# Four buffers for x, two for each kind of store, products behind their own chunk's transposes, feed-forward columns between the compression products

### What is the reference?

```
mod = silu(c) @ wmod                    # six sections: sa, ca, ga, sb, cb, gb
h = layernorm(x) * (1 + ca) + sa
q = rmsnorm(rope(h @ Wq_c @ Wq_up));  k = rmsnorm(rope(h @ Wk));  v = h @ Wv
ck = rmsnorm(h.reshape(b, t / 16, 16 * 512) @ W_comp)       # one compressed key per 16 tokens
attn = window attention(q, k, v) + attention over ck(q, ck), 16 heads, each with a sink
x = x + ga * ((attn @ Wg) @ Wo)         # ga, gb: magnitude at least 0.25
h = layernorm(x) * (1 + cb) + sb
x = x + gb * (down(silu(gate(h)) * up(h)))                  # quantised weights
```

### Which lines change?

- x has four buffers, two in `arena` and two (`x_late`) in the place that the ring `go_raw` takes later. All of x is requested without a wait, ahead of W_comp, one half of the rows by SyncE's queue and the other by ScalarE's.
- q, k and v have two buffers each for their stores.
- TensorE does transposes, q product and key and value product of one chunk, then the next chunk; each of the four groups of transposes releases its own step on ScalarE.
- VectorE normalises chunks 1 and 2 ahead of its q and k work on chunk 0. The low parts of v and the stores come later in the order of their engines.
- The columns of the feed-forward sections come between compression products 11 and 12 and behind product 15, and not ahead of them all; their sections are loaded into `mod_two` once a gate row is done. The second gate row comes four compression products earlier.
- Zeros and the constants `kons` are transferred after the last chunk.

```diff
-    xs = arena[:, 0:TWO].rearrange("p (s t c) -> p s t c", s=2, t=CHUNK)
+    x_soon = arena[:, 0:TWO].rearrange("p (s t c) -> p s t c", s=2, t=CHUNK)
+    xs = x_soon[:, 0], x_soon[:, 1], x_late[:, 0], x_late[:, 1]
...
     def load_go(sp, n):
         if n >= 4:
             sp.wait_ge(go_lo, n - 3)
+        else:
+            sp.wait_ge(hT_mm, KC * (3 + n // 2))
...
         sp.dma_start(raw_qkv[:], W_qkv).then_inc(w_in, 16)
-        load_x(1)
+        for c in range(1, CHUNKS):
+            load_x(sp, c, 0)
         for piece in range(PIECES_COMP // 2):
             load_comp(piece)
-        load_x(2)
         sp.wait_ge(mod_mm, 1)
         for piece in range(PIECES_COMP // 2, PIECES_COMP):
             load_comp(piece)
-        load_x(3)
+        sp.wait_ge(hT_mm, KC * 2)
+        sp.dma_start(mod_two[:, 0], wmod[:, 2]).then_inc(w_in, 16)
+        sp.dma_start(mod_two[:, 1], wmod[:, 5]).then_inc(mod_in, 16)
         for n in range(4):
             load_go(sp, n)
-        for n in range(2):
-            sp.dma_start(mod_cols[:, n], wmod[:, 3 + n]).then_inc(cols_in, 16)
-        sp.wait_ge(hT_mm, CHUNKS - 1)
-        sp.dma_start(mod_two[:, 0], wmod[:, 2]).then_inc(w_in, 16)
-        sp.wait_ge(hT_mm, CHUNKS)
-        sp.dma_start(mod_two[:, 1], wmod[:, 5]).then_inc(mod_in, 16)
...
+        for n in range(2):
+            sp.wait_ge(gate_mm, n + 1)
+            sp.dma_start(mod_two[:, n], wmod[:, 3 + n]).then_inc(cols_in[n], 16)
...
     def scalar(act):
...
             act.dma_start(sinkb[half_rows(h)], sink[h].partition_broadcast(R)).then_inc(small_in, 16)
+        for c in range(1, CHUNKS):
+            load_x(act, c, 1)
...
         def channels(c, b):
-            act.wait_ge(hT_mm, c + 1)
             for k in range(KC):
+                act.wait_ge(hT_mm, KC * c + k + 1)
...
     def vector(dve):
...
+        normal(1)
+        normal(2)
+        query_key(0)
+        normal(3)
+        value(0, 0)
+        for c in range(1, CHUNKS):
+            if c >= 2:
+                key(c - 2)
+            query_key(c)
+            if c < CHUNKS - 1:
+                value(c, c // (CHUNKS // BATCH))
...
     def tensor(pe):
...
         transpose(0)
         query(0)
-        transpose(1)
         pe.wait_ge(mod_done, 2)
         key_value(0)
-        for i in range(2, CHUNKS + 1):
-            if i < CHUNKS:
-                transpose(i)
-            query(i - 1)
-            key_value(i - 1)
-            key(i - 2)
+        for c in range(1, CHUNKS):
+            transpose(c)
+            query(c)
+            key_value(c)
+            key(c - 1)
...
-        pe.wait_ge(h_done, KC * CHUNKS)
-        pe.wait_ge(cols_in, 2 * 16)
-        for n in range(2):
-            columns(n, mod_cols[:, n]).then_inc(cols_mm, 1)
         for m in range(M):
             comp(m)
-            if m == LAST_KEY - 1:
+            if m == 3:
                 pe.wait_ge(q_lo, CHUNKS)
                 gate_rows(0, w_in, 32)
-            elif m == LAST_KEY:
+            elif m == 7:
+                gate_rows(1, mod_in, 16 * BATCH + 16)
                 key(CHUNKS - 1)
-            elif m == M - 5:
-                gate_rows(1, mod_in, 16 * BATCH + 16)
+            elif m == 11:
+                pe.wait_ge(cols_in[0], 16)
+                columns(0, mod_two[:, 0]).then_inc(cols_mm, 1)
+        pe.wait_ge(cols_in[1], 16)
+        columns(1, mod_two[:, 1]).then_inc(cols_mm, 1)
         fold_step(0)
```

More of the change, by code:

```diff
@@ L252, in projection_buffers @@
     made = {}
-    for part in (under_fold, under_wup, under_ga, beside_go, under_raw_up, beyond):
+    for part in (under_fold, under_wup, under_ga, under_go_raw, under_go, under_raw_up, beyond):
         for name, (shape, dt) in part.items():
@@ L270, in front_programs @@
     TWO = 2 * KC * C
-    xs = arena[:, 0:TWO].rearrange("p (s t c) -> p s t c", s=2, t=CHUNK)
+    x_soon = arena[:, 0:TWO].rearrange("p (s t c) -> p s t c", s=2, t=CHUNK)
+    xs = x_soon[:, 0], x_soon[:, 1], x_late[:, 0], x_late[:, 1]
     silu_rows = arena[:, TWO:TWO + KC * P].rearrange("p (k n) -> p k n", k=KC)
     mod_two = arena[:, 0:TWO].rearrange("p (n k c) -> p n k c", n=2, k=KC)
-    mod_cols = own["mod_cols"]
+    q_out, v_out, k_out = ((own[name + "_even"], own[name + "_odd"]) for name in "qvk")
     gates, sign, mag = rows4[:, 0:2], rows4[:, 2], rows4[:, 3]
@@ L278, in front_programs @@
         "table_in", "rope_in", "mod_in", "w_in", "small_in", "late_in"))
-    x_even, x_odd = sem("x_even"), sem("x_odd")
+    x_in = [sem(f"x_in{c}") for c in range(CHUNKS)]
     comp_in = [sem(f"comp_in{r}") for r in range(PIECES_COMP)]
     ring_in = [sem(f"ring_in{r}") for r in range(4)]
-    shift_in, scale_in, cols_in = map(sem, ("shift_in", "scale_in", "cols_in"))
+    shift_in, scale_in = map(sem, ("shift_in", "scale_in"))
+    cols_in = [sem(f"cols_in{n}") for n in range(2)]
     zeroed, csil_done, mod_mm, mod_done = map(sem, ("zeroed", "csil_done", "mod_mm", "mod_done"))
@@ L311, in stored @@
         sp.wait_ge(zero_stored, 16 * (2 * BATCH + 2))
-        sp.wait_ge(q_stored, 16 * CHUNKS)
-        sp.wait_ge(v_stored, 2 * 16 * CHUNKS)
-        sp.wait_ge(k_stored, 16 * CHUNKS)
+        for slot in range(2):
+            sp.wait_ge(q_stored[slot], 16 * CHUNKS // 2)
+            sp.wait_ge(v_stored[slot], 2 * 16 * CHUNKS // 2)
+            sp.wait_ge(k_stored[slot], 16 * CHUNKS // 2)
     def sync(sp):
[L317 to L325, removed]
         def load_comp(piece):
@@ L357, in sync, with load_x @@
             load_go(sp, n)
-        sp.wait_ge(v_stored, 2 * 16 * CHUNKS)
+        sp.wait_ge(v_stored[0], 2 * 16 * CHUNKS // 2)
         sp.dma_start(raw_up[:], Wq_up).then_inc(late_in, 16)
+        for n in range(2):
+            sp.wait_ge(gate_mm, n + 1)
+            sp.dma_start(mod_two[:, n], wmod[:, 3 + n]).then_inc(cols_in[n], 16)
         for n in range(6, STEPS - HG):
             load_go(sp, n)
+    def load_x(queue, c, half):
+        for t in range(CHUNK):
+            queue.dma_start(xs[c][half_rows(half), t], token_rows(x_tok, c * CHUNK + t, half)).then_inc(x_in[c], 16)
     def scalar(act):
-        for t in range(CHUNK):
-            act.dma_start(xs[half_rows(1), 0, t], token_rows(x_tok, t, 1)).then_inc(x_even, 16)
+        load_x(act, 0, 1)
         act.wait_ge(mod_in, 16 * BATCH)
@@ L417, in store_value, with key @@
                 act.dma_start(v_parts[kind][first * P:(first + CHUNK) * P].rearrange("(t p) b n -> p t (b n)", p=P),
-                              v_out[:, :, kind].rearrange("p t b n -> p t (b n)").bitcast(F32)).then_inc(v_stored, 16)
+                              v_out[c % 2][:, :, kind].rearrange("p t b n -> p t (b n)").bitcast(F32)).then_inc(v_stored[c % 2], 16)
+        def key(c):
+            slot = c % 2
+            act.wait_ge(kT_mm, c + 1)
+            if c >= 2:
+                act.wait_ge(k_stored[slot], 16 * (c // 2))
+            act.activation(k_out[slot][:, 0], bank[7][:].rearrange("p (t n) -> p t n", t=CHUNK),
+                           ACT.Copy, scale=kqw[:, 0:1]).then_inc(k_hi, 1)
         def store_key(c, b):
@@ L422, in store_key @@
             act.dma_start(k_parts[:, :, (c * CHUNK + b + 1) * P:((c + 1) * CHUNK + b + 1) * P],
[L423 to L430, removed]
+                          k_out[c % 2][:].rearrange("p a t n -> p a (t n)").bitcast(F32)).then_inc(k_stored[c % 2], 16)
         def go_high(n):
@@ L448, in scalar @@
         act.wait_ge(zeroed, 2)
-        for i in range(CHUNKS + 1):
-            if i < CHUNKS:
-                channels(i, i // (CHUNKS // BATCH))
-            if i == 0:
+        batch = lambda c: c // (CHUNKS // BATCH)
+        for c in range(CHUNKS):
+            channels(c, batch(c))
+            if c == 0:
                 act.dma_start(rope_all[:], table[:, K_ROPE:K_ROPE + TPB * P]).then_inc(rope_in, 16)
[L454 to L458, removed]
                 act.wait_ge(sink_steps, 1)
                 act.activation(sink_e[:], sink_e[:], ACT.Exp).then_inc(sink_steps, 1)
-            if i >= 1:
-                query_key_value(i - 1, (i - 1) // (CHUNKS // BATCH))
-            if i >= 2:
-                key(i - 2)
[L465 to L471, removed]
+            if c >= 1:
+                value_parts(c - 1, batch(c - 1))
+                store_value(c - 1)
+            if c >= 2:
+                key(c - 2)
+                store_key(c - 2, batch(c - 2))
+            query(c)
+            key_value(c, batch(c))
+        go_high(0)
+        value_parts(CHUNKS - 1, BATCH - 1)
+        store_value(CHUNKS - 1)
+        key(CHUNKS - 2)
+        store_key(CHUNKS - 2, BATCH - 1)
+        act.dma_start(kons[:], table[:, 0:K_PERSIST]).then_inc(rope_in, 16)
+        for b in range(BATCH):
+            first = b * (TPB + 1) * P
+            act.dma_start(k_parts[:, :, first:first + P], zeros[:].bitcast(F32)).then_inc(zero_stored, 16)
+            act.dma_start(v_parts[0][first:first + P], zeros[:].bitcast(F32)).then_inc(zero_stored, 16)
```

(67 more changed lines are left out.)

88 lines of the change are left out of this document (45 added, 43 removed).

### Where does the old version spend its time?

How to read it: one execution, slowest core, us unless ns; L and a number is a source line. 1 busy time by engine, 2 the same in 40 slices (tenths; PEclk the granted TensorE clock), 3 DMA queues, 4 the chain that set the end, 5 groups by cost and what they waited for, 6 DMA issues and landing times. The chain is left out here.

```text
span 930.0 us, 16449 instructions
## 1 busy us (share of the span) xinstructions
PE 879.2 (95%) x4974; PEld 747.2 (80%) x4974; DVE 639.0 (69%) x1223; ACT 556.7 (60%) x1537; POOL 551.9 (59%) x751
## 2 busy tenths in 40 slices
PE   7799999799999999998999999999699999999996
PEld 7578887688888888887888888888577788888885
DVE  3534566898899899999998999898756433332313
ACT  2344155788888878877888888886355424324221
POOL 0234002789999999998999999997243222232222
PEclk9898999999999999999999999999999999999999
DMA  9987256114233241251332312513070020110101
GB/s 297 372 327 240 100 170 230 32 47 154 61 104 102 74 140 46 66 170 55 102 92 77 135 50 68 194 39 125 16 302 1 1 91 1 45 46 1 46 1 47
DMA packets 62643, 99.17 MB, mean 107 GB/s; under 512 B 15728, under 2 KB 43888, under 8 KB 59120
## 3 DMA queue, kind: packets, MB, share of 16 engines
q1 hardware_dynamic: 50128, 70.03, 23.0%
q10 hardware_dynamic: 12448, 28.24, 8.6%
HBM read 80.55 MB, written 26.35 MB: 115 GB/s over the span
## 5 line engine op out<-in xcount | busy, mean ns | idle before, releaser
L998 PE MATMUL banks<-fold,aoT 128*128 128x512 f32 x768 | 204.5, 402 | 2.2 <-DVE aoT L1234 2.2
L1825 POOL TENSOR_TENSOR gus<-arena,gus 128x512 fp32r<-128x512 f32 x43 | 65.1, 1513 | 176.9 <-ACT gus L1727 176.9
L998 PEld LDWEIGHTS banks<-fold,aoT 128*128 128x128 f32 x768 | 136.0, 190 | 25.3 <-DVE aoT L1234 2.5
L1791 DVE SCALAR_TENSOR_TENSOR arena<-banks,sg,arena 128x512 f32<-128x512 f32 x44 | 33.1, 752 | 128.6 <-ACT arena L1722 128.6
L1391 POOL TENSOR_TENSOR both<-pp,kons 64x512 fp32r<-64x512 f32 x64 | 104.5, 1633 | 0.2 <-ACT pp L1149 0.2
L998 PE MATMUL banks<-k_st,qT 128*128 128x256 f32 (+6 forms) x768 | 103.1, 283 | 0.0
L1722 ACT ACTIVATE arena<-banks,sg 128x512 f32<-128x512 f32 x44 | 30.4, 691 | 120.1 <-PE banks L1681 120.1
L998 PEld LDWEIGHTS banks<-k_st,qT 128*128 128x128 f32 x768 | 92.3, 190 | 0.5 <-DVE qT L1279 0.5
L1643 PE MATMUL banks<-w_hi,gus 128*128 128x512 f32 x352 | 87.2, 390 | 1.9 <-DVE gus L1796 1.1
L1681 PE MATMUL banks<-hT_even,w_hi 128*128 128x512 f32 x338 | 82.0, 393 | 6.3 <-issue 3.4
L1681 PE MATMUL banks<-hT_odd,w_hi 128*128 128x512 f32 x352 | 83.8, 390 | 0.0
(11 more groups left out here) (189 smaller groups left out, 1965.3 us busy)
## 6 DMA issues: line engine op xcount, KB each, us to landing
arena<-in_wq_blocks ACTq DMA_DIRECT2D x8, 1056.0 KB, 4.7
wq_words<-in_wq_blocks ACTq DMA_DIRECT2D x8, 1056.0 KB, 7.7
w_lo<-wq_words SPq DMA_DIRECT2D x11, 768.0 KB, 8.4
go_raw<-in_w_go SPq DMA_DIRECT2D x16, 512.0 KB, 5.6
k_st<-k_parts SPq DMA_DIRECT2D x32, 192.0 KB, 2.8
comp_raw<-in_w_comp SPq DMA_DIRECT2D x4, 1024.0 KB, 13.2
v_st<-v_parts SPq DMA_DIRECT2D x32, 128.0 KB, 2.1
x_t<-in_L_attn_h SPq DMA_DIRECT2D x32, 128.0 KB, 2.6
```

The source lines that it names most:

```text
L998: last = pe.matmul(out, lhs[a], rhs[b], start=start and q == 0 and u == 0, stop=stop and q == n - 1 and u == 2)
L1791: dve.scalar_tensor_tensor(gu[:, n % 2], GU[2 * (n % 2) + 1][:], sg[:, 1, h:h + 1], gu[:, n % 2], ALU.mult, ALU.mult).then_inc(gued, 1)
L1825: pool.tensor_tensor(gus[:, n % 2, 1], gu[:, n % 2], gus[:, n % 2, 0].bitcast(F32), ALU.subtract).then_inc(gu_lo, 1)
```

### What were the times without the change?

| | before |
|---|---|
| median of 3 runs | 934.12 us (933.61 to 938.98) |
| profiled execution, its own time | 931.8 us |
| its span in the profile | 930.0 us |
| TensorE busy | 879.2 us (95%) |
| VectorE busy | 639.0 us (69%) |
| ScalarE busy | 556.7 us (60%) |
| GpSimd busy | 551.9 us (59%) |

### What was expected?

The prediction took TensorE, 95% busy, to bound the kernel. Idle time and low clock removed, less three added costs, gave 10.4 - 1.5 - 2 - 0.5 = 6.4 us less: 927.7 us, between 923 and 933.

### What happened to the run time?

New time over old: 1.0046, so close to no change.

The changed kernel took 939.56 us (median of 14 runs, 934.63 to 941.61) against 933.87 us for the kernel before (14 runs, 931.71 to 938.98): ratio 1.0046, 95% interval 1.0031 to 1.0060. Run again beside the experiments, 12 times, it took 935.14 us against 933.64, ratio 1.0014 (0.9997 to 1.0031). It is at best as fast as before, at worst 0.6% slower; both intervals exclude the forecast 927.7 us, a ratio of 0.9934.

The account below looks back on a forecast made before the run.

Parts of the forecast that it names:

- the band that it gave the highest chance, within 1%: Whole kernel: time within 1% of the kernel before, chance 0.72; faster by over 1% 0.20, slower by over 1% 0.08.
- 7.2 us of waits before transposes: First stage: TensorE's waits for normalised x go, 7.2 us, of which 5.45 before chunk 2 and 1.47 before chunk 1.
- 1.8 before key and value products: First stage: TensorE's waits for scaled keys go, 1.8 us, as VectorE delivers them ahead of its work on v.
- 1.7 of low clock: Behind the 5.45 us idle time: 16 transposes take 1.97 us and not 3.67, 1.7 us less.
- the way to slower: Strongest slower case, about 937 us: x delays scale by 5 us, VectorE holds back chunk 0's keys, column halves lower the clock.
- 1.5 us for q products that stand right behind their own transposes: First stage: each q product waits for ScalarE's first step, 0.5 us for each of three chunks, 1.5 us added.
- 2 us for x on ScalarE's queue, through the scale section: Start of first stage: ScalarE's queue requests 1.5 MB of x early, so the scale section comes 2 us later.
- 0.5 us for columns in two halves: Compression stage: columns keep their 9.57 us; the clock falls behind them at the same cost or once more, 0.5 us on average.
- What follows moves up or down with TensorE: After the first stage: the rest depends on TensorE alone and should move up with it; no separate size.

### Why was the prediction wrong?

The forecast was 927.7 us and faster by 6.4 us; measured was 939.56 us against 933.87, and 935.14 against 933.64 when run again. So the band that it gave the highest chance, within 1%, is right, and the direction and the size are not. The waits that the change was forecast to take out were taken out. Two new ones on the same engine, TensorE, took their place: 6.3 us, which the prediction had no term for, and 5.9 us, of which it had 0.5.

**Main cause: two transfers requested too late.** The changed kernel requests the two sections of `mod` for the feed-forward columns only once the gate rows have freed their buffer, and in SyncE's order behind ring pieces 4 and 5, of which piece 5 waits for VectorE, and VectorE for ScalarE. Both requests went out at 94.6 us, while the first gate row was done at 85.1. TensorE stood 6.3 us for the first section and then ran its columns at low clock (6.99 us against 3.63 at full clock). From the end of the four chunks to the first fold product it took 6.8 us more than before, which is more than the 3.8 us that the chunks gave. With the two requests moved ahead of pieces 4 and 5, and nothing else changed, the kernel took 929.18 us, 10.4 us less than the changed kernel in its first measurement, 6.0 less than in its second, and 0.6% less than the kernel before (ratio 0.9938, 0.9913 to 0.9964), so this more than covers the loss. Putting the columns between the products is not to blame: in the kernel before, with its early request kept, it took 934.22 us, ratio 0.9988 (0.9956 to 1.0021).

**Second cause.** VectorE normalises chunk 2 before it makes the low part of q of chunk 0. ScalarE waits for this low part to issue the store of q, and has shift and scale of chunk 1 behind that store in its order. It stood 12.05 us, TensorE 5.9 us before the q product of chunk 1, which then took 6.63 us and not 3.6: 8.9 us lost. With VectorE's and ScalarE's orders cut finer, so that each low part that a store needs comes ahead of the next chunk's normalising (and the rope table requested earlier), the chunks ended 7.6 us earlier. That is shown in the profile, not in the time: the kernel took 933.32 us, its sections still late, against 935.14 for the changed kernel run beside it, and the intervals overlap.

Point by point:

- *7.2 us of waits before transposes, 1.8 before key and value products and 1.7 of low clock go, 10.4 together.* These terms add up to 10.7; 10.4 comes out with the two waits before chunks 1 and 2 alone (6.9 us). They did go. But from the first transposes to the end of the four chunks the changed kernel took 58.9 us against 62.6: 3.8 us were kept. This is the first step that failed. The prediction said that VectorE "now delivers ahead of its work on v", which is true, and passed over the 6 us of normalising that were put ahead of the q and k work of chunk 0. Its sentence on the way to slower named VectorE's order, but for the keys of chunk 0 and not for the q that ScalarE waits to store; the 937 us that it gave are 0.3% slower, and it set no chance for them.
- *1.5 us for q products that stand right behind their own transposes.* The mechanism holds, the size doesn't: 5.9 us of wait and 3.0 us of low clock at chunk 1, nothing at chunks 2 and 3 in the first profile, 0.89 us at chunk 2 in the second. The prediction priced ScalarE's own work, 0.5 us a chunk, and not what ScalarE waits for ahead of it.
- *2 us for x on ScalarE's queue, through the scale section.* Too much at that place: TensorE waited 1.8 us for scale, as before, and the first transposes started 0.35 us later, less than they vary between profiles (17.8 to 19.0 us over all kernels). The cost came one chunk later: the rows of chunk 1 were there at 23.82 us against 20.60, and at 21.48 in the profile with x on one queue. That kernel took 934.18 us; against 935.14 for the changed kernel the gain is not shown.
- *0.5 us for columns in two halves.* Near for the clock in the first profile, where columns and the compression products behind took 16.4 us without the wait against 15.9 before, but with luck: part of this is low clock behind the wait, and in the second profile the same rows took 17.9 us and the first fold step another 2.2 too many. Wrong by the 6.3 us of wait for the columns' section, for which the sum had no term: this is the failed step that decided the outcome. The prediction treated the columns as work of TensorE and never asked when their weights are requested; the diff had the answer, in the lines of SyncE's program.
- *What follows moves up or down with TensorE.* True in the pair of profiles: +3.4 us at the first fold product, +3.7 in the span. It isn't true of every run. A second profiled execution had the same two waits and a span 5.1 us longer, all of it low clock behind the columns' first half, in the first fold step and in the opening of attention. This is most likely why the median of the first 14 runs lies 4 us above that of the 12 later ones: 8 of the 14 and 2 of the 12 took over 939 us, with a mean granted clock of 0.975 to 0.981, and those of the 26 under 936 us have 0.980 to 0.983. It is not a clean split, one of 937.07 us has 0.984, and what makes an execution a long one is open.

The gain was there to be had. With the sections requested early, VectorE's and ScalarE's orders cut finer and x on one queue the kernel took 925.46 us and 923.88 us when run again (ratios 0.9900 and 0.9888), and with the columns in eight pieces 922.00 us (0.9856, 0.9817 to 0.9895), 1.4% below the kernel before. The edits don't add up in full. Leaving out three quarters of the column products brought the fold products 9.7 us forward and the time 3.3 us down: TensorE then waited 5.9 us for ScalarE, which had waited 4.9 us for the transfer of Wq_up, now behind the sections in SyncE's queue. And the profiles of most of the faster kernels show the clock low in the opening of attention (0.91 from 160 to 200 us, against 1.00 in the profile of the kernel before; but 0.91 as well in that of the kernel before with the columns between the products). What sets off that fall was not tried.

### What carries over to other kernels?

A change of order is priced on each engine's queue, not on the engine that bounds: for each moved operation ask what now stands behind it, which in-order engine waits for it only to issue a store or a load, and what else that engine holds back. When a buffer is shared to free another, find the line that requests the next content and read every wait ahead of it in its queue; moving two requests up by a few lines was worth 6 to 10 us here. Then ask what the moved request now stands ahead of: here it was a transfer that ScalarE waited 5 us for. And give each wait on TensorE the price of the low clock behind it too: 5.9 us of waiting cost 8.9 in one execution, 5.6 us cost 7.5 in another.

### What did the runs show of the hardware?

The low level of the clock (0.50 in the windows, 1.2 of 2.4 GHz) came behind idle stretches of 2 to 6 us, but not behind each of them (1.97 us idle at one place of attention: the q product behind took 0.94 us in one execution, 1.62 in another), and also with no idle time ahead. Two-wide products, 32 with 128x128 weights in 3.6 us at full clock, kept TensorE's records busy without a gap, and the clock was at 0.50 behind or within them: in the kernel before over 64 of them (9.57 us), in others behind 32. In stretches of 8 (0.95 us), with a quarter of the work, and of 8 with one of 16 at the end, with all of it, the clock stayed at 1.00 until the first fold step was done, in one profile of each kernel. The low clock is shown to come with the long stretches; that it comes from the width of the products is not. The Trainium skill, page "TensorE: Matmul & The Clock Gate", section "HAM oscillation — how this bites in real kernels", tells of the clock falling in waits for transfers; the changed kernel's 6.3 us wait with its 6.99 us row agrees. These runs show it behind rows without idle time as well.

One window of the changed kernel, at the end of its wait (window, length, busy time and number of instructions of TensorE, its weight loads, VectorE, ScalarE and GpSimd, granted clock, DMA share, GB/s):

```profile
100.00:105.00 5.00, 2.66 (x13) 2.66 (x13) 4.46 (x8) 2.15 (x2) 0.00 (x0) 0.50 0.99 356
```

And two of the kernel before, in its 64 column products (81.3 to 90.9 us) and behind them, busy all through:

```profile
85.00:90.00 5.00, 5.00 (x29) 5.00 (x28) 1.95 (x3) 0.00 (x0) 2.86 (x5) 0.58 0.59 208
90.00:95.00 5.00, 5.00 (x25) 5.00 (x25) 2.36 (x2) 2.13 (x4) 0.00 (x0) 0.50 0.98 347
```
